# Projections of a prologue moved into the idle score banks, and the maxima of a chunk finished in four of seven double units

## The edit

In the prologue the projections of keys and values before the first row no longer use the ring but the four score banks, idle until then; the first scores wait until these are copied out. The maxima of chunk 0 are no longer one block behind all projections of chunks 0 and 1 but are mixed in among those of chunks 1 and 2. The first two key steps run ahead of the query projection, the key and value weights are loaded ahead of the query weights, and the next key steps wait for the query split, whose banks they take. In the second layer the first context loads are issued without waiting for the end of the experts, and the 16 clock-keeping matmuls at its start are left out. In the steady part, the maxima of the next chunk go 5, 4, 5, 5 into the first four double units and 4, 5, 4 of the chunk after that into the last three; before it was 4, 4, 4, 4, 3 and then 7, 6.

```diff
@@ -128,22 +128,28 @@
     def score(g):
         return [("s", g // UNITS, g % UNITS), ("e", g // UNITS, g % UNITS)] if g < NCH * UNITS else []
 
-    plan = [("k", 0, 0), ("k", 0, 1), ("k1", 0, 0), ("k", 0, 2), ("k", 0, 3), ("k2", 0, 0), ("k1", 0, 1), ("k2", 0, 1)]
-    plan += [("v", 0, n) for n in range(4)] + [("k", 1, n) for n in range(4)] + [("v", 1, n) for n in range(4)]
-    plan += [("k1", 1, 0), ("k1", 1, 1), ("k2", 1, 0), ("k2", 1, 1)]
-    plan += some(2 * H, 0) + [("row", 0, 0)] + [("k", 2, n) for n in range(2)] + score(0) + [("k", 2, n) for n in range(2, 4)] + score(1)
+    def pair(kind, c, first):
+        return [(kind, c, first), (kind, c, first + 1)]
+
+    plan = pair("k", 0, 0) + [("k1", 0, 0)] + pair("k", 0, 2) + [("k2", 0, 0), ("k1", 0, 1), ("k2", 0, 1)]
+    plan += pair("v", 0, 0) + pair("v", 0, 2) + pair("k", 1, 0) + some(4, 0)
+    plan += [("k", 1, 2), ("k1", 1, 0)] + some(2, 0) + [("k", 1, 3)] + some(4, 0)
+    plan += [("v", 1, 0), ("k1", 1, 1)] + some(2, 0) + [("v", 1, 1), ("k2", 1, 0)] + some(4, 0)
+    plan += [("v", 1, 2)] + some(2, 0) + [("v", 1, 3), ("k2", 1, 1)] + some(4, 0)
+    plan += [("k", 2, 0)] + some(2, 0) + [("k", 2, 1)] + some(8, 0)
+    plan += [("row", 0, 0)] + pair("k", 2, 2) + score(0) + score(1)
 
     values = {0: (0, 1), 2: (2, 3)}
     keys = {3: (0, 1), 5: (2, 3)}
     for c in range(NCH):
-        per_pair = ((8, 8, 8, 8, 0) if c == 0 else (4, 4, 4, 4, 3)) + (7, 6)
+        per_pair = ((8, 8, 8, 8, 4) if c == 0 else (5, 4, 5, 5, 4)) + (5, 4)
         for w in range(UNITS // 2):
             if w == 5 and c + 1 < NCH:
                 plan.append(("row", c + 1, 0))
             plan += [("pv", c, 2 * w), ("pv", c, 2 * w + 1)]
             if w == UNITS // 2 - 1:
                 plan.append(("ot", c, 0))
-            limit = c + 1 if w < 5 else c + 2
+            limit = c + 1 if w < 4 else c + 2
             n = per_pair[w]
             plan += some(n // 4, limit) + score(c * UNITS + 2 * w + 2) + some(n // 4, limit)
             plan += score(c * UNITS + 2 * w + 3) + some(n // 4, limit)
@@ -171,6 +177,7 @@
+SCORE_BANKS = 4
@@ -207,13 +214,16 @@
 
 def banks_of(plan):
 
-    out, last = {}, {}
+
+    out, last, taken = {}, {}, [0, 0]
     for step in plan:
         if step[0] in RING_STEPS:
-            bank = len(out) % RING
+            early = step[0] in "kv" and ("row", 0, 0) not in out
+            bank = RING + (taken[1] + 2) % SCORE_BANKS if early else taken[0] % RING
+            taken[early] += 1
             out[step] = (bank, last.get(bank))
             last[bank] = step
-    return out
+    return out, [last[RING + n] for n in range(SCORE_BANKS)]
 
 
 def build(nc, a, out):
@@ -377,7 +387,8 @@
         TAILS = (slice(0, TAIL), slice(TAIL, P))
         AHEAD = {"row": 0, "v": 0, "o": 1, "b": 0, "k": 0}
         PLAN = schedule()
-        BANKS = banks_of(PLAN)
+        BANKS, BEFORE_SCORES = banks_of(PLAN)
+        SPOT = [ring[:, n] for n in range(RING)] + [st[:, n] for n in range(SCORE_BANKS)]
 
 
         @block.sync
@@ -393,11 +404,11 @@
             load(cols[:, :], a["cols"], "const_in")
 
             def attention_weights(lay):
-                load(wx[:, 0], chunked(a[f"{lay}_wq"]), f"{lay}_wq_in")
                 load(wkv[:, 0], a[f"{lay}_wkv"][:, 0:P].rearrange("n p d -> p n d"), f"{lay}_wkv_in")
                 for part in range(2):
                     load(wkv[part * TAIL:(part + 1) * TAIL, 1], a[f"{lay}_wkv"][:, P:CC].rearrange("n p d -> p n d"),
                          f"{lay}_wkv_in")
+                load(wx[:, 0], chunked(a[f"{lay}_wq"]), f"{lay}_wq_in")
                 load(wx[:, 1], chunked(a[f"{lay}_wo"]), f"{lay}_wo_in")
 
             def load_ctx(lay, par, at):
@@ -474,9 +485,9 @@
                 load(ew[e]["W1"], chunked(a["ffn_W1"][e]), f"expert_in{e}")
                 load(ew[e]["W2"], chunked(a["ffn_W2"][e]), f"expert_in{e}")
 
-            sp.wait_ge(*done_of("ffn_done"))
             load_ctx("L1", 0, 0)
             load_ctx("L1", 1, CK)
+            sp.wait_ge(*done_of("ffn_done"))
 
             def weights1():
                 for name in ("Wq", "Wk", "Wv", "Wphi_q", "Wphi_k", "W1", "controller"):
@@ -602,7 +613,28 @@
                     last.then_inc(sem("g_result_full"), 1)
 
             def attention(lay):
-                keep_clock(WARM[0])
+                def keys(c, n):
+
+                    m, hf = n // 2, n % 2
+                    if n == 0:
+                        pe.wait_ge(sem(f"{lay}_ctx_in{c % 2}"), 16 * PROJECTION_LOADS * (c // 2 + 1))
+                    if (c, n) == (0, 2):
+                        pe.wait_ge(*done_of(f"{lay}_q_split"))
+                    mm(SPOT[BANKS["k", c, n][0]][:, 0:HALF], wkv[:, 0, 0, m * P:(m + 1) * P],
+                       ctxt[:, c % 2, 0, hf * HALF:(hf + 1) * HALF], stop=False, skip_group_check=True)
+                    if hf:
+                        for half, rows_of in enumerate(TAILS):
+                            last = mm(SPOT[BANKS["k", c, n - 1 + half][0]][:, 0:HALF],
+                                      wkv[rows_of, 1, 0, m * P:(m + 1) * P],
+                                      ctxt[rows_of, c % 2, 1, half * HALF:(half + 1) * HALF], start=False,
+                                      skip_group_check=True)
+                        last.then_inc(sem(f"{lay}_k_full"), 2)
+
+                if lay == "L0":
+                    keep_clock(WARM[0])
+                pe.wait_ge(sem(f"{lay}_wkv_in"), 16 * PROJECTION_LOADS)
+                keys(0, 0)
+                keys(0, 1)
                 transpose2(xn, 0, f"{lay}_ln_normed", f"{lay}_xT_full")
                 keep_clock(WARM[1])
                 pe.wait_ge(*done_of(f"{lay}_xT_ready"))
@@ -610,8 +642,6 @@
                 for m in range(KC):
                     project(pb[1][:, m * P:(m + 1) * P], lambda k: wx[:, 0, k, m * P:(m + 1) * P],
                             lambda k: xT[:, k], f"{lay}_q_full")
-                pe.wait_ge(sem(f"{lay}_wkv_in"), 16 * PROJECTION_LOADS)
-
                 for step in PLAN:
                     kind, c, n = step
                     if kind in RING_STEPS:
@@ -619,28 +649,17 @@
                         if before:
                             name, per = FREE[before[0]]
                             pe.wait_ge(sem(f"{lay}_{name}"), before[1] * per + before[2] + AHEAD[before[0]] + 1)
-                    if kind == "k":
-                        m, hf = n // 2, n % 2
-                        if n == 0:
-                            pe.wait_ge(sem(f"{lay}_ctx_in{c % 2}"), 16 * PROJECTION_LOADS * (c // 2 + 1))
-                        mm(ring[:, bank, 0:HALF], wkv[:, 0, 0, m * P:(m + 1) * P],
-                           ctxt[:, c % 2, 0, hf * HALF:(hf + 1) * HALF], stop=False, skip_group_check=True)
-                        if hf:
-                            for half, rows_of in enumerate(TAILS):
-                                last = mm(ring[:, BANKS[(kind, c, n - 1 + half)][0], 0:HALF],
-                                          wkv[rows_of, 1, 0, m * P:(m + 1) * P],
-                                          ctxt[rows_of, c % 2, 1, half * HALF:(half + 1) * HALF], start=False,
-                                          skip_group_check=True)
-                            last.then_inc(sem(f"{lay}_k_full"), 2)
+                    if kind == "k" and (c, n // 2) != (0, 0):
+                        keys(c, n)
                     if kind == "v":
                         for t in range(2 * n, min(2 * n + 2, TPC)):
-                            mm(ring[:, bank, (t % 2) * D:(t % 2 + 1) * D], ctxt[:, c % 2, 0, t * P:(t + 1) * P],
+                            mm(SPOT[bank][:, (t % 2) * D:(t % 2 + 1) * D], ctxt[:, c % 2, 0, t * P:(t + 1) * P],
                                wkv[:, 0, 1], start=(t % 2 == 0), stop=False, skip_group_check=True)
                         if n % 2:
                             for t in (2 * n - 2, 2 * n, 2 * n - 1, 2 * n + 1):
                                 if t < TPC:
                                     rows_of = TAILS[t // 2 % 2]
-                                    last = mm(ring[:, BANKS[(kind, c, t // 2)][0], (t % 2) * D:(t % 2 + 1) * D],
+                                    last = mm(SPOT[BANKS[(kind, c, t // 2)][0]][:, (t % 2) * D:(t % 2 + 1) * D],
                                               ctxt[rows_of, c % 2, 1, t * P:(t + 1) * P], wkv[rows_of, 1, 1],
                                               start=False, skip_group_check=True)
                             last.then_inc(sem(f"{lay}_v_full"), 2)
@@ -663,6 +682,10 @@
                                 pe.wait_ge(sem(f"{lay}_ones_in"), 16)
                                 pe.wait_ge(*done_of(f"{lay}_qst_copied"))
                         pe.wait_ge(sem(f"{lay}_exp_done"), c * UNITS + n + 1)
+                        if c == 0 and n < 2:
+                            for before in BEFORE_SCORES[2 * n:2 * n + 2]:
+                                name, per = FREE[before[0]]
```

(5 more changed lines are left out.)

## What the kernel has to compute

```python
q = (query @ Wq + bq).reshape(B, Nq, H, D).transpose(0, 2, 1, 3)
k = (key_value @ Wk + bk).reshape(B, Nkv, H, D).transpose(0, 2, 1, 3)
v = (key_value @ Wv + bv).reshape(B, Nkv, H, D).transpose(0, 2, 1, 3)
attn = jnp.einsum('bhqd,bhkd->bhqk', q, k) * scale      # D = 16, H = 16, Nq = 128, Nkv = 12544
attn = jnp.clip(attn, -CLAMP, CLAMP)
attn = jax.nn.softmax(attn, axis=-1)
x = jnp.einsum('bhqk,bhkd->bqhd', attn, v).reshape(B, Nq, Cq)
return x @ Wo + bo
```

## Where the time went without the edit

| | |
|---|---|
| time, median of 3 runs | 1334.6 us (1331.09 to 1335.19) |
| the profiled execution: its own time, its span | 1336.05 us, 1333.9 us |
| mean granted clock of TensorE | 0.944 |
| TensorE matmul busy | 1145.3 us, 86% of the span |
| vector engine busy | 718.0 us, 54% |
| scalar engine busy | 694.2 us, 52% |
| GpSimd busy | 202.3 us, 15% |
| chain of waits, by engine | PE 69%, DVE 19%, ACT 6%, issue 4%, DMA 1% |

### One profiled run, no edit

The page is one execution under the profiler, slowest core; times in us unless marked ns, Lnnn a source line. Parts: engine busy times, 40 slices in busy tenths (PEclk is TensorE's granted clock), DMA queues, the critical chain, the costliest instruction groups (busy, mean ns, idle before and its releaser), DMA issues.

```text
span 1333.9 us, 30134 instructions
## 1 busy us (share of the span) xinstructions
PE 1145.3 (86%) x13043; PEld 765.2 (57%) x13043; DVE 718.0 (54%) x1356; ACT 694.2 (52%) x995; POOL 202.3 (15%) x114
## 2 busy tenths in 40 slices
PE   8889999999999997617899989999999999998777
PEld 4356556655555565516796355656555555565565
DVE  2555565555556564388223555565555565564252
ACT  3356665666656656442213356566666565655322
POOL 0222212222212110000000222122221211210000
PEclk9799999999999999868999799999999999989899
DMA  9453444344334350340806644443443444340270
GB/s 217 117 129 95 111 113 112 96 100 101 99 87 112 84 164 2 120 165 0 315 2 141 150 111 112 112 111 97 100 100 90 97 112 109 73 139 2 79 261 5
DMA packets 83925, 144.90 MB, mean 109 GB/s; under 512 B 9992, under 2 KB 73360, under 8 KB 83280
## 3 DMA queue, kind: packets, MB, share of 16 engines
q1 hardware_dynamic: 82896, 142.85, 40.4%
q10 hardware_dynamic: 896, 0.12, 0.1%
HBM read 64.64 MB, written 0.15 MB: 49 GB/s over the span
## 4 chain that ended last, share of the span: by engine, by line
PE 69%; DVE 19%; ACT 6%; issue 4%; DMA 1%; SPq 0%; ACTq 0%; DVEq 0%
PE ring L542 36%; PE st L542 16%; PE ot L542 15%; DVE mpart L1257 10%; ACT work L991 2%; ACT arena L957 2%; PE ring L689 1%; DVE arena L1396 1%; PE ring L657 1%; DMA arena<-rows 1%; DMA wkv<-L_wkv 0%; SPq L386 0%; DVE mneg L1262 0%; DVE nmb L1265 0%; ACT arena L1027 0%
## 5 line engine op out<-in xcount | busy, mean ns | idle before, releaser
L1257 DVE TENSOR_REDUCE mpart<-ring 128x1 f32<-128x448 f32 x896 | 526.1, 620 | 410.9 <-PE ring L542 406.7
L991 ACT ACTIVATE work<-st 128x1024 f32<-128x1024 f32 x392 | 381.4, 1021 | 171.5 <-PE st L542 167.0
L542 PE MATMUL ring<-arena,qst 96*128 96x448 bf16 x896 | 310.4, 377 | 27.4 <-ACT arena L957 14.3
L542 PE MATMUL st<-qst,arena 97*128 97x128 bf16 x3136 | 245.4, 226 | 0.0
L542 PE MATMUL ot<-work,arena 128*17 128x128 f32 x6272 | 222.7, 279 | 21.0 <-ACT work L991 20.3
L542 PEld LDWEIGHTS st<-qst,arena 97*128 97x128 bf16 x3136 | 212.3, 101 | 44.1 <-issue 17.5
L503 POOL TENSOR_TENSOR arena<-arena 128x896 f32<-128x896 f32 x52 | 98.1, 1886 | 669.0 <-ACT arena L964 668.7
L542 PEld LDWEIGHTS ot<-work,arena 128*17 128x17 f32 x6272 | 152.5, 98 | 77.0 <-ACT work L991 38.2
L542 PEld LDWEIGHTS ring<-arena,qst 96*128 96x128 bf16 x896 | 83.0, 99 | 166.4 <-issue 74.5
L542 PE MATMUL ring<-wkv,warena 64*128 64x256 f32 (+1 forms) x784 | 154.7, 394 | 3.9 <-ACT arena L975 3.2
L542 PE MATMUL ring<-warena,wkv 128*128 128x448 f32 x448 | 153.9, 582 | 2.3 <-DMA warena<-ctxT 1.1
(11 more groups left out here) (281 smaller groups left out, 670.7 us busy)
## 6 DMA issues: line engine op xcount, KB each, us to landing
arena<-arena SPq DMA_DIRECT2D x336, 224.0 KB, 3.6
arena<-ffn_W SPq DMA_DIRECT2D x16, 1024.0 KB, 13.1
warena<-ctxT SPq DMA_DIRECT2D x28, 448.0 KB, 3.9
warena<-ctxT SPq DMA_DIRECT2D x56, 224.0 KB, 4.6
arena<-f SPq DMA_DIRECT2D x2, 4096.0 KB, 25.2
arena<-scratch_bc SPq DMA_DIRECT2D x1, 2048.0 KB, 7.1
arena<-rows SPq DMA_DIRECT2D x1, 1792.0 KB, 7.0
warena<-w_in_proj SPq DMA_DIRECT2D x1, 1024.0 KB
```

Of the source, the lines that this page charges most:

```text
L542: return nc.tensor.matmul(o, l, r, start=start, stop=stop, **kw)
L991: nc.scalar.activation(pbuf[:, n % 2], st[:, 2 * (n % 2):2 * (n % 2) + 2].rearrange("p b k -> p (b k)"), ACT.Exp).then_inc(*signal(f"{lay} ...
L1257: V.reduce_max(mpart[:, 2 * h + hf:2 * h + hf + 1], ring[:, BANKS[step][0], 0:HALF], AX_X).then_inc(*signal(f"{lay}_b_max"))
```

## Measured

New time over old: 0.970, so faster.

| | before | after |
|---|---|---|
| median | 1332.84 us (1330.45 to 1335.19, 4 runs) | 1293.12 us (1290.28 to 1294.69, 4 runs) |
| ratio | | 0.970, 95% interval 0.9672 to 0.9727 |
| span of the profiled execution | 1333.9 us | 1291.1 us |
| mean granted clock of TensorE | 0.944 | 0.967 |

The account below looks back on a forecast made before the run. The prediction took TensorE, busy 86% of the span, to bound the kernel. From 1334.6 us it subtracted 44 us for the row's wait and 16 us for the two prologues, giving 1275 us, range 1260 to 1297.

Parts of the forecast that it names:

- both terms: The two gains subtracted in the forecast: 44 us from the row's wait in the steady part, 16 us from the two prologues.
- TensorE idles 2.2 us at the row in 24 chunks: Row step: finishing the last three maxima one double unit earlier removes the wait for the negated maximum, about 53 us.
- A fifth of it goes back: Steady part: the scalar engine gets less slack in shortened double units with key copies; of about 53 us, 44 stay.
- The two prologues give 16 us: Prologues of both layers: interleaving chunk 0's maxima with projections brings the first product with the values earlier, 16 us together.
- the start of the maxima: First prologue: interleaved, the 32 maxima can start near 28 us instead of 36.1 us.
- their end: First prologue: the 32 maxima end near 47 us instead of 53.4 us.
- 32 maxima: First prologue: chunk 0's maxima take 17.3 us of vector time and some 2 us of gaps.
- The expected 2.5 us for the keys of chunk 2: Prologue: the first half of chunk 2's keys is done by the end of the maxima, another 2.5 us.
- forecast 8 us earlier: First prologue: the first product with the values comes about 8 us before 62.6 us.
- Slower at 1345 us: Rival, whole kernel: scalar engine falls behind, TensorE waits over 2.5 us more per chunk; about 1345 us; chance of slower 0.03.
- the other half of this rival: Prologue: the query chain, delayed behind the keys, eats the prologue's gain; part of the about 1345 us case.

## Review

### Why the prediction was right in direction and range, and too large in both terms

The forecast was 1275 us, within 1260 to 1297; 1293.1 us were measured. **The main cause of the 40 us is that TensorE's wait, now removed, no longer takes its clock down: some 26 of the 43 us between the two profiled executions.** Before, TensorE stood idle 2.2 us in each chunk until the negated maximum was ready, and in 11 of 20 middle intervals its granted clock then fell from 2.4 to 1.2 GHz (1.0 to 0.5) for 3.4 us; such a chunk took 36.8 instead of 35.17 us. Filling this wait with 6 dummy matmuls, with no useful work moved, made the old kernel 1.7% faster (1313.2 against 1335.5 us). The Trainium skill, "TensorE: Matmul & The Clock Gate", section "What's actually happening", says "the default state is throttled, and activity releases the throttle"; the trace with the filled wait agrees, with a granted clock of 1.00 in every middle chunk.

The 42.8 us between the two profiled spans (1333.9 and 1291.1 us), worked out from the times of the 28 row steps (the transposed maximum, once a chunk, 14 a layer), with the kernel filled by 6 dummies standing for the old order at full clock:

| part | us |
|---|---|
| clock kept, between row steps 2 and 14 of both layers | 26.1 |
| order of the maxima, middle chunks (row steps 2 to 12) | 1.0 |
| order of the maxima, last two intervals of each layer (row steps 12 to 14) | 8.1 |
| prologues and all else outside row steps 2 to 14 | 7.6 |

How: row steps 2 to 14 of both layers take 845.7 us before, 819.6 us with the 6 dummies, 810.5 us after. Between 2 and 12 of a layer it is 350.2 us with the dummies and 349.7 us after, 0.5 us a layer. Over half of the third line is won in the last interval, from row step 13 to 14, where no projections are left and no maximum waits for a copy out of the ring: it falls from 26.5 and 26.4 us with the dummies to 24.8 and 23.6 us. The last line is 42.8 - 35.2, and uncertain by some 3 us: with the new split alone, where the code outside these steps is that of before, this part took 2.6 us more than before.

Point by point:

- *TensorE idles 2.2 us at the row in 24 chunks; this goes, 53 us.* The wait went as foretold (4.1 us in two places are left, the first row of each layer). This step was right, but its price was not.
- *A fifth of it goes back, to a scalar engine with less slack; 44 us are kept.* This is the step that failed. At full clock the new order kept only 9.1 us (1.0 + 8.1). In the middle chunks nearly all went back: 35.17 to 34.97 us. It did not go to the scalar engine's work as such but to the ring: the new split puts two maxima behind a pair of projections in four double units, in three of which there was one before (the fourth had four, and waited already), and the second waits for a bank to be copied out, about 0.62 us each. I had seen that the ring has three banks and did not count them. With that maximum moved in front of the double unit, the chunk took 33.29 us and the kernel 1256.8 us, so 1.9 us of the expected 2.2 us a chunk were there to be had. The waits for exponentials, which I had blamed, are 0.7 us a chunk in the kernel after.
- *What was missing:* the clock. The mean of 0.944 stood in the table, and the page's clock line showed little; I took a wait of 2.2 us at 2.2 us. It was worth about 1.1 us a chunk more. This omission (26 us) covers for the failed step, so the steady part came out at 35 us where I had said 44: that it came so close, and that the sum fell inside the range, was luck. With the new split alone, before's prologues kept, the kernel took 1304.9 us against 1338.6.
- *The two prologues give 16 us.* They gave 7 to 10 us: half a point by the ratios, 10 us between the spans with and without the new prologues. Mis-sized were the start of the maxima (31.3 us, not 28) and their end (52.7, not 47). And 32 maxima took 21.4 us, not 19: the ring lets three run ahead, and then the vector engine waits 0.8 to 1.3 us at each of the four blocks of projections between its five groups. What the start at 28 us underrated is the query chain: in the first layer the keys ahead of the queries put the end of the query split off from 13.4 to 18.2 us; TensorE idled 2.35 us for it and ran the next eight key matmuls mostly at half clock. With the queries first again the first row step of this layer came 2.9 us earlier and the kernel took 1288.3 us.
- *Where the prologues' gain lies.* The stretch from the end of the query split to the first row step became shorter: in the first layer from 41.3 us (40.2 us in the run with the new split and the old prologues) to 35.8 us, in the second from 41.5 to 35.9 us. In the first layer the later split took this back: the first row step came 0.7 us earlier, and not even that is shown to be the prologue's, since with the new split of the maxima and the old prologue it came at 54.0 us too. In the second layer it came 6.5 us earlier, counted from the start of the last addition of the experts (49.1 us before, 42.6 us after), 0.8 us of it ahead of the end of the query split, where 32 records of clock-keeping matmuls (3.7 us) are left out, and 5.7 us behind it, where a wait of 1.1 us for the context is gone too; how the 5.7 us divide between this wait, the free banks and the new order was not tried. That the first keys run there while the experts' sum is still being added brought nothing that shows: with the queries first again it was 42.7 us. The expected 2.5 us for the keys of chunk 2 came out at 1.6 and 2.0 us, between the first two row steps of each layer. So the first product with the values, forecast 8 us earlier, came 1.6 us earlier in the first layer (61.0 against 62.6 us) and, counted from the experts again, 7.8 us earlier in the second. These gains make 10.8 us; the code between and behind the layers took 3.1 us more in the trace of after, which leaves the 7.6 us of the table. Why it did is open.
- *Slower at 1345 us:* the scalar engine never fell behind that far; its busy time is 22.0 of 34.97 us in a middle chunk. The delayed query chain, the other half of this rival, was real, but cost about 3 us.

### What to carry to other kernels

An idle stretch of TensorE has two prices, its length and the clock that it may take from the work behind it; cut the trace at a periodic instruction and compare the periods, since two kinds of period with unequal granted clock show the second price at once. A few dummy matmuls that fit inside a wait tell the two apart (here 6, 1.6 us in a wait of 2.2 us); 12, which did not fit, cost as much as they returned (1339.2 against 1338.6 us). When work is moved in a strict order, count the shared buffers at its new place: here a second step behind two others on a ring of three buffers, four times a chunk, gave back nearly all that a removed wait of 2.2 us had won.

### What the runs showed of the hardware that was not expected

- An idle stretch of 2.2 us, between stretches in which TensorE is busy, is enough for the granted clock to fall to 1.2 GHz, but not each time: in 11 of 20 middle intervals, for 3.4 us each, 1.6 us of time. With the stretch cut into 0.34 and 0.18 us by dummies, or with seven waits of up to 0.5 us spread over the chunk, it did not fall in any middle chunk of that trace.
- The two layers of the kernel after ran their middle chunks at 34.96 to 34.97 us, every one, and the old kernel with the new split alone took 34.97 to 34.98 us: with the clock steady, a chunk's time repeats to 0.02 us, so a change of a tenth of a microsecond in it can be read from a single trace.
